# Graph attention on eight cores: the opening in halves, and one tile in two of the edge masks handed between ScalarE and VectorE by another schedule

### Which function is being tuned?

```python
h = x @ W.T + b_W                                   # x: 8192 x 128
e = (h @ a1)[:, None] + (h @ a2)[None, :] + b_a[0]  # 8192 x 8192
e = where(e > 0, e, 0.2 * e)
scores = where(adj > 0, e, -9e15)                   # adj: 8192 x 8192 int32
out = layernorm(x + softmax(scores, axis=1) @ h)
```

### What was edited?

- The first four tiles get an x transfer of their own (258 KB), column scores, scales and, by two tiles, products, high and low parts; the next four follow as a range of their own, with their x transfer behind the first pair's adjacency. Later x transfers move behind a later pair's.
- The first pair's signs, edges and masks are made tile by tile, and TensorE may start with tile 0 alone; ScalarE makes the sign of tile 1.
- In pairs 1 to 8 the next pair's edges are made after the pair's negative mask, product, low part and scores, and no longer between its positive and its negative mask.
- ScalarE's share of the edges (one tile of a pair) was in every odd pair from 5 to 31, 14 pairs. It is now in no pair below 8, in three pairs of four from 8 to 21, and in one of four later, 12 pairs. VectorE makes the other edges. Sums of squares on ScalarE are now behind pairs 3, 5, 7, 9, 23, 26, 29 and 31.
- Column scores run ten pairs ahead and no longer twelve. The last reduction of the sums of squares moves to the closing stage.

```diff
@@ -40,10 +40,11 @@
 PART_RING = 8
 FIRST = 2
 LAST = 6
-AHEAD = 12
+AHEAD = 10
 QUAD = 4
 PROD_RING = 2
-SHARED = 5
+EARLY_PAIRS = 8
+LATE_PAIR = 22
 EDGE = 0x38
 WORD = 0x01010101
...
@@ -187,32 +190,43 @@
 
 
         SCORES_AT = [[] for p in range(PAIRS)]
-        for t in range(GROUP, 2 * GROUP):
-            SCORES_AT[0].append(t)
-        for t in range(2 * GROUP, 4 * GROUP):
-            SCORES_AT[t // 4 - 3].append(t)
-        for t in range(4 * GROUP, TILES):
+        for n, at in enumerate([0, 1, 2, 3, 4, 5, 6, 8, 9]):
+            SCORES_AT[at] += range(QUAD * (n + 1), QUAD * (n + 2))
+        for t in range(5 * GROUP, TILES):
             SCORES_AT[t // PAIR - AHEAD].append(t)
 
-        X_AFTER = [0, 1, 3] + [g * PPG - AHEAD + 1 for g in range(4, GROUPS)]
-
-        SQUARES_AFTER = [3] + [g * PPG + 1 for g in range(1, GROUPS)]
-
-        PRODUCT_AT = {2: 2, 3: 3}
-        PRODUCT_AT.update({2 * q - 4: q for q in range(4, QUADS)})
-
-        HIGH_AT = {3: 2}
-        HIGH_AT.update({2 * q - 2: q for q in range(3, QUADS)})
-
-        SCALES_AT = {1: 1, 3: 2}
-        SCALES_AT.update({g * PPG - 5: g for g in range(3, GROUPS)})
-
-        FACTORS_AT = {1: 1, 3: 2}
-        FACTORS_AT.update({g * PPG - 6: g for g in range(3, GROUPS)})
+        RANGES = [(0, QUAD), (QUAD, GROUP)] + [(g * GROUP, (g + 1) * GROUP) for g in range(1, GROUPS)]
+
+        def range_of(q):
+
+            return q if q < 2 else q // 2 + 1
+
+        X_AFTER = {1: 2, 3: 3, 5: 4, 7: 5}
+        X_AFTER.update({(r - 1) * PPG - AHEAD - 1: r for r in range(6, GROUPS + 1)})
+
+        SQUARES_AT = {3: 0, 5: 1, 7: 2, 9: 3, 23: 4, 26: 5, 29: 6, 31: 7}
+
+        PRODUCT_AT = {1: 1, 3: 2, 4: 3, 6: 4, 7: 5}
+        PRODUCT_AT.update({2 * q - 4: q for q in range(6, QUADS)})
+
+        HIGH_AT = {2: 1, 4: 2, 5: 3, 7: 4, 8: 5}
+        HIGH_AT.update({2 * q - 2: q for q in range(6, QUADS)})
+
+        LOW_AT = {2: 1, 4: 2}
+        LOW_AT.update({2 * q - 1: q for q in range(3, QUADS)})
+
+        SCALES_AT = {1: 1, 3: 2, 5: 3, 7: 4}
+        SCALES_AT.update({(r - 1) * PPG - 5: r for r in range(5, GROUPS + 1)})
+
+        FACTORS_AT = SCALES_AT
 
         def on_scalar(p):
 
-            return p >= SHARED and p % 2 == 1
+            if p < EARLY_PAIRS:
+                return False
+            if p < LATE_PAIR:
+                return p % 4 > 0
+            return p % 4 == 1
 
         def act_edges_before(p):
 
...
@@ -245,8 +259,11 @@
         def _(sp):
             sp.dma_start(par[:, 0:EARLY], params[:, 0:EARLY]).then_inc(params_in, 16)
 
-            def x_load(g):
-                sp.dma_start(x_all[:, g * GROUP:(g + 1) * GROUP, :].rearrange("p t d -> p (t d)"), x_groups[g]).then_inc(x_in[g], 16)
+            def x_load(r):
+                lo, hi = RANGES[r]
+                g, at = lo // GROUP, lo % GROUP
+                sp.dma_start(x_all[:, lo:hi, :].rearrange("p t d -> p (t d)"),
+                             x_groups[g, :, at * DA:(at + hi - lo) * DA]).then_inc(x_in[r], 16)
 
             x_load(0)
             sp.dma_start(xt_own[:], x_t[:]).then_inc(xt_in, 16)
@@ -255,6 +272,7 @@
 
                     for k in range(PAIR):
                         sp.dma_start(adj_ring[:, 0, k * R:(k + 1) * R], adj_t[0, :, k * R:(k + 1) * R]).then_inc(first_in[k], 16)
+                    x_load(1)
                 else:
                     if p >= ADJ_RING:
 
...
             act.wait_ge(s1_sb, 2)
             act.wait_ge(consts, 4)
             for p in range(PAIRS):
                 if p >= 1:
-                    for k in range(PAIR):
-                        signs(p, k)
+                    signs(p, 0)
+                signs(p, 1)
                 if on_scalar(p):
                     shared_edges(p)
                 if p in FACTORS_AT:
                     column_factors(FACTORS_AT[p])
                 if p in HIGH_AT:
                     high_parts(HIGH_AT[p])
-                if p in SQUARES_AFTER:
-                    sum_of_squares(SQUARES_AFTER.index(p))
+                if p in SQUARES_AT:
+                    sum_of_squares(SQUARES_AT[p])
                 if p == PAIRS - 6:
 
                     act.wait_ge(late_in, 16)
...
@@ -502,19 +525,24 @@
             pe.wait_ge(e0_step, 2)
             pe.wait_ge(tops_done, 1)
             pe.wait_ge(w2_sb, 1)
-            pe.wait_ge(s1_col_step, 1)
             pe.wait_ge(index_sb, 1)
 
             def tile_ready(t):
                 p = t // PAIR
-                if t % PAIR == 0:
+                if t == 0:
+                    pe.wait_ge(first_neg, 1)
+                elif p == 0 or t % PAIR == 0:
                     pe.wait_ge(neg_done, p + 1)
-                if t % QUAD == 0:
-                    pe.wait_ge(lo_done, t // QUAD + 1)
+                if p < QUAD // PAIR:
+                    pe.wait_ge(first_lo, p + 1)
+                elif t % QUAD == 0:
+                    pe.wait_ge(lo_done, t // QUAD)
 
             for t in range(TILES - LAST):
                 tile_ready(t)
                 for b in range(BLOCKS):
+                    if t == 0 and b == 6:
+                        pe.wait_ge(s1_col_step, 1)
                     last = tile_sums(t, b)
                 if t % PAIR == PAIR - 1:
                     last.then_inc(pair_done, 1)
...
                     dve.wait_ge(tops_step, 3)
-                nc.vector.tensor_copy(x_all[:, some, D:DA].rearrange("p t a -> p (t a)"), tops[:, 4:5].to_broadcast([P, GROUP])).then_inc(top_col, 1)
+                nc.vector.tensor_copy(x_all[:, lo:hi, D:DA].rearrange("p t a -> p (t a)"), tops[:, 4:5].to_broadcast([P, hi - lo])).then_inc(top_col, 1)
                 dve.wait_ge(tops_done, 1)
-                dve.wait_ge(v_exp, 2 * (g + 1))
-                nc.vector.tensor_scalar(vk[:, :, some], v[:, :, some], tops[:, 5:6], W_TOP, ALU.mult, ALU.mult).then_inc(vk_done, 1)
+                dve.wait_ge(v_exp, 2 * (r + 1))
+                nc.vector.tensor_scalar(vk[:, :, lo:hi], v[:, :, lo:hi], tops[:, 5:6], W_TOP, ALU.mult, ALU.mult).then_inc(vk_done, 1)
+
+            def x_times_v(out, lo, hi):
+
+                return nc.vector.tensor_tensor(out, x_all[:, lo:hi, :].rearrange("p t (a d) -> p t a d", a=1).to_broadcast([P, hi - lo, 2, DA]),
+                                               vk[:, :, lo:hi].rearrange("p m (t a) -> p t m a", a=1).to_broadcast([P, hi - lo, 2, DA]),
+                                               ALU.mult)
+
+            def first_product(k):
+
+                lo, hi = k * PAIR, (k + 1) * PAIR
+                dve.wait_ge(top_col, 1)
+                dve.wait_ge(vk_done, 1)
+                x_times_v(prod[:, 0, lo:hi, :, :], lo, hi).then_inc(first_prod, 1)
 
             def product(q):
 
-                some = slice(q * QUAD, (q + 1) * QUAD)
-                dve.wait_ge(vk_done, q * QUAD // GROUP + 1)
-                if q >= PROD_RING:
-                    dve.wait_ge(lo_done, q - PROD_RING + 1)
-                nc.vector.tensor_tensor(prod[:, q % PROD_RING, :, :, :],
-                                        x_all[:, some, :].rearrange("p t (a d) -> p t a d", a=1).to_broadcast([P, QUAD, 2, DA]),
-                                        vk[:, :, some].rearrange("p m (t a) -> p t m a", a=1).to_broadcast([P, QUAD, 2, DA]),
-                                        ALU.mult).then_inc(prod_done, 1)
+                dve.wait_ge(vk_done, range_of(q) + 1)
+                if q == 2:
+                    dve.wait_ge(first_lo, 2)
+                elif q > 2:
+                    dve.wait_ge(lo_done, q - PROD_RING)
+                x_times_v(prod[:, q % PROD_RING, :, :, :], q * QUAD, (q + 1) * QUAD).then_inc(prod_done, 1)
+
+            def first_low_parts(k):
+
+                lo, hi = k * PAIR, (k + 1) * PAIR
+                dve.wait_ge(first_prod, k + 1)
+                dve.wait_ge(first_hi, k + 1)
+                nc.vector.tensor_tensor(parts[:, lo:hi, :, DA:PARTS], prod[:, 0, lo:hi, :, :], parts[:, lo:hi, :, 0:DA],
+                                        ALU.subtract).then_inc(first_lo, 1)
 
             def low_parts(q):
 
-                dve.wait_ge(prod_done, q + 1)
+                dve.wait_ge(prod_done, q)
                 if 2 * q >= PART_RING:
                     dve.wait_ge(pair_done, 2 * q + 2 - PART_RING)
-                dve.wait_ge(hi_done, q + 1)
+                dve.wait_ge(hi_done, q)
                 nc.vector.tensor_tensor(quad_parts(q, DA), prod[:, q % PROD_RING, :, :, :], quad_parts(q, 0), ALU.subtract).then_inc(lo_done, 1)
 
             def first_signs(k):
...
@@ -721,44 +773,58 @@
                 nc.vector.scalar_tensor_tensor(flags[:, 0:1], ranges[:, 5:6], HEADROOM * HEADROOM, ranges[:, 6:7], ALU.is_gt, ALU.max).then_inc(range_step, 1)
 
             column_scales(0)
-            product(0)
-            product(1)
-            low_parts(0)
-            first_edges(0)
-            first_edges(1)
-            dve.wait_ge(first_edge, PAIR)
-            dve.engine_nop().then_inc(edge_done, 1)
```

(127 more changed lines are left out.)

### What does the profiler show before the change?

The page is one execution under the profiler, slowest core; times in us unless marked ns, Lnnn a source line. Parts: engine busy times, 40 slices in busy tenths (PEclk is TensorE's granted clock), DMA queues, the critical chain, the costliest instruction groups (busy, mean ns, idle before and its releaser), DMA issues.

```text
span 156.1 us, 4166 instructions; the slowest of 8 cores (155.0 to 156.1 us)
## 1 busy us (share of the span) xinstructions
PE 137.1 (88%) x1614; PEld 122.7 (79%) x1614; DVE 140.5 (90%) x374; ACT 122.0 (78%) x167; POOL 1.1 (1%) x10
## 2 busy tenths in 40 slices
PE   5887199877879999999999999999999999999620
PEld 1564189777869988999999999999999999999420
DVE  4389969999999999999999999999999999767880
ACT  3119356089999999999989989999999999336660
POOL 2000000000000000000000000000000000000000
PEclk9999758999999999999999999999999999999985
DMA  4889998999999999999999999999999600000111
GB/s 50 244 195 392 312 336 278 353 325 343 311 342 317 352 344 307 317 342 328 318 315 339 338 342 338 329 344 334 332 321 327 252 38 0 4 2 2 48 50 50
DMA packets 7656, 39.87 MB, mean 255 GB/s; under 512 B 848, under 2 KB 2128, under 8 KB 3664
## 3 DMA queue, kind: packets, MB, share of 16 engines
q1 hardware_dynamic: 7632, 39.56, 77.5%
HBM read 39.03 MB, written 0.52 MB: 253 GB/s over the span
## 4 chain that ended last, share of the span: by engine, by line
PE 55%; DVE 19%; DMA 11%; issue 7%; SPq 3%; ACT 1%; DVEq 0%; ACTq 0%
PE psum L496 28%; PE psum L494 26%; DMA adj_ring<-adj_t 11%; DVE scrap L608 3%; DVE parts L651 3%; DVE prod L640 3%; DVE masks L671 2%; DVE masks L676 2%; DVE edge L666 1%; SPq L249 1%; DVE y L794 1%; SPq L257 1%; PE psum L528 1%; DVE stats L799 1%; ACT parts L341 1%
## 5 line engine op out<-in xcount | busy, mean ns | idle before, releaser
L494 PE MATMUL psum<-parts,masks 128*128 128x258 f16 x512 | 120.5, 276 | 8.2 <-DVE s_col L690 4.3
L496 PE MATMUL psum<-parts,masks 128*128 128x129 f16 x1024 | 120.5, 224 | 0.0
L496 PEld LDWEIGHTS psum<-parts,masks 128*128 128x128 fp8e4 x1024 | 101.2, 99 | 7.5
L333 ACT ACTIVATE sign<-s_row,s_neg 128x1024 int8<-128x1024 f32 x62 | 67.3, 1136 | 0.0
L494 PEld LDWEIGHTS psum<-parts,masks 128*128 128x128 fp8e4 x512 | 51.0, 100 | 10.0 <-DVE masks L676 5.0
L666 DVE TENSOR_SCALAR edge<-adj_ring 128x2048 uint8<-128x2048 int32 (+1 forms) x31 | 30.2, 974 | 1.8 <-DMA adj_ring<-adj_t 1.8
L671 DVE SCALAR_TENSOR_TENSOR masks<-edge,sign 128x512 uint32<-128x512 uint32 x32 | 21.8, 682 | 0.2 <-ACT edge L346 0.2
L676 DVE SCALAR_TENSOR_TENSOR masks<-edge,masks 128x512 uint32<-128x512 uint32 x32 | 21.8, 681 | 0.1
L651 DVE TENSOR_TENSOR parts<-prod,parts 128x1032 f16<-128x1032 f32 x16 | 19.6, 1222 | 0.1
L640 DVE TENSOR_TENSOR prod<-x_all,vk 128x1032 f32<-128x1032 f32 x16 | 19.5, 1223 | 0.0
L341 ACT CAST parts<-prod 128x1032 f16<-128x1032 f32 x16 | 16.9, 1056 | 2.9 <-DVE prod L640 2.7
(11 more groups left out here) (85 smaller groups left out, 61.7 us busy)
## 6 DMA issues: line engine op xcount, KB each, us to landing
adj_ring<-adj_t SPq DMA_DIRECT2D x31, 1024.0 KB, 25.7
x_all<-x_groups SPq DMA_DIRECT2D x8, 516.0 KB, 23.4
adj_ring<-adj_t SPq DMA_DIRECT2D x2, 512.0 KB, 10.5
xt_own<-x_t SPq DMA_DIRECT2D x1, 512.0 KB, 7.5
x_rows<-x_own SPq DMA_DIRECT2D x1, 512.0 KB, 26.6
out<-o SPq DMA_DIRECT2D x8, 64.0 KB, 1.6
par<-params SPq DMA_DIRECT2D x1, 128.0 KB, 26.6
par<-params SPq DMA_DIRECT2D x1, 66.0 KB, 2.6
```

The lines of the kernel that those rows point to most:

```text
L333: nc.scalar.activation(sign[:, p % SIGN_RING, k * R:(k + 1) * R], s1_row[:], ACT.Sign, bias=s2_neg[:, t:t + 1], scale=-1.0).then_inc(sign_ ...
L494: nc.tensor.matmul(acc_pos(b), mask(0), part(0, 0, PARTS), start=(t == 0), stop=(t == TILES - 1), skip_group_check=True)
L496: last = nc.tensor.matmul(acc_neg(b), mask(1), part(1, lo, lo + DA), start=False, stop=(t == TILES - 1 and lo > 0), skip_group_check=True)
```

### How long did it take before?

| | before |
|---|---|
| time, median of 3 runs | 158.0 us (157.09 to 158.64) |
| profiled execution: its own time | 157.93 us |
| profiled execution: span | 156.1 us |
| busy: TensorE, VectorE, ScalarE | 137.1, 140.5, 122.0 us |
| 16 to 20 us: TensorE busy, granted clock | 1.16 us, 0.72 |
| 20 to 24 us | 4.00 us, 0.50 |
| 32 to 36 us | 3.18 us, 1.00 |
| 36 to 40 us | 2.68 us, 1.00 |
| 60 to 80 us: TensorE busy, matmuls | 20.00 us, 264 |
| 60 to 80 us: VectorE, ScalarE busy | 20.00, 18.90 us |
| 131 to 142 us: TensorE busy | 11.00 us |
| SyncE's queue: adjacency, each pair | 1,024 KB, 31 issues and two halves |
| x, each group of eight tiles | 516 KB, 8 issues |
| data moved between 20 and 100 us | 278 to 353 GB/s in all slices |

### What did the forecast say?

The prediction took TensorE to bound the kernel once saturated from pair 9, with VectorE, and at the start also the DMA, setting the pace before: 158.0 - 2.7 + 0.2 for small new waits gave 155.5 us, range 153.8 to 157.6.

### What happened to the run time?

Run time went up by 1.4%.

The time rose from 158.1 us (median of 4 runs, 157.1 to 158.6) to 160.1 us (160.0 to 160.3). The ratio is 1.014, with a 95% interval of 1.010 to 1.018; it leaves out one of the four runs after, in which the cores of one die ran 1.6 us longer than the others. The profiled execution took 160.18 us with a span of 158.4 us on its slowest core.

A forecast was written before the change was run, and what follows sets the result against it.

The forecast's parts named there:

- the sign: Whole kernel: faster by over 1% at chance 0.70, within 1% 0.21, slower by over 1% 0.09.
- The opening: Kernel start: TensorE starts near 14.5 us instead of 18.8; pair 1's negative mask ends near 19.6 instead of 25.15.
- the earlier transfers: Ahead of pairs 2 to 5: one x transfer of 516 KB less brings their adjacency 1.6 us earlier.
- the cost of pairs 1 to 7 on VectorE: Before TensorE is saturated: about 4.5 us a pair on VectorE, more than TensorE's 3.64 us.
- 56.7 us for pair 9's mask: Where TensorE becomes saturated: pair 9's negative mask near 56.7 us against 59.45, about 2.7 us earlier.
- The head start: Lead from the opening and earlier transfers: mostly spent in pairs 1 to 7, about 2.7 us left at pair 9.
- TensorE should just stay fed: Pairs 9 to 21: VectorE needs about 3.6 us a pair, ScalarE about 3.5, so TensorE is kept supplied.
- the danger I named: Pairs 9 to 21: VectorE-ScalarE mutual waits lose 0.3 us each, 3.9 in all, ending near 159.3; slower by over 1%: 0.09.

### Why was the prediction wrong?

I predicted 155.5 us; the kernel takes 160.1 us, and the sign was wrong. The main cause of the outcome is that VectorE, which hands TensorE its masks, needs 35.8 us from pair 1's negative mask to pair 8's instead of 30.1 us (core 0), and this is more than the 4.8 us that the new opening gains. The largest single part is the new order, in which VectorE makes a pair's edges directly ahead of the mask that reads them: 1.9 us. Put alone into the kernel before, that order cost 2.0 us of its time.

1. **The opening gave nearly what was forecast.** I put TensorE's first tile near 14.5 us and pair 1's negative mask near 19.6 us. On the slowest core they came at 15.1 and 20.5 us, before the change at 18.8 and 25.1; on core 0 at 13.8 and 19.2. VectorE's wait for pair 2's transfer (0.8 to 1.5 us) is gone, so the earlier transfers did their part too.

2. **The step that failed is the cost of pairs 1 to 7 on VectorE.** The forecast gave each of these pairs about 4.5 us; 5.1 us were measured. The terms it lists (two masks of 0.6, edges 1.15, products and low parts 0.8 each, four scores 0.84) already add up to 4.8 us. The 5.7 us by which that stretch grew are about, from the start-to-start times of the two traces: 1.9 us from the order (0.31 us in each of six pairs, as pair 1's part lies ahead of its mask), 1.1 us for the two tiles of edges that ScalarE gave back, 1.1 us for pair 2's edges and 1.1 us for a product that used to be made ahead of pair 1's mask, and 0.4 us for the scales. The order was in the forecast with the price of instructions that don't depend on one another: 0.60 us for a mask and 1.15 us for edges. In the new order the edges stand directly ahead of the mask that reads them, and that mask directly ahead of the second one; then the steps are 1.32 and 0.73 us. The 0.73 us stood in the trace of before only in pairs 0 and 31, the 1.32 us nowhere. The same order put alone into the kernel before, in six pairs and without any added instruction, made it 2.0 us slower (157.8 to 159.8 us), and VectorE 1.6 us longer from pair 1 to pair 8. The forecast's terms also leave out the scales and the three small instructions of the row factors, and the longest stretch, pair 7 to 8, took 5.8 us. Stepping through the list, the forecast had 37.1 us from pair 1's mask to pair 9's; it was 39.5. With the 0.9 us that the opening missed on the slowest core, 56.7 us for pair 9's mask became 60.1.

 The Trainium skill, "VectorE: DVE Perf Modes", section "The DRAIN you can't avoid", says that a chain of eight VectorE copies takes equally long with a semaphore after each or only after the last. The traces here differ: from a mask to the next instruction it is 0.73 us if that one waits for the mask, and 0.60 us if it doesn't. For this kernel the measurement decides.

3. **The head start was mostly work put off.** The second product, pair 2's edges and eight column scores (0.21 us each, 1.7 us) were made before pair 1's mask. The product and the edges now come between pair 1 and pair 8, the eight scores behind pair 8. On an in-order engine that is busy all the time, TensorE's earlier start is then paid back in waits: 7.3 us for masks instead of 3.2 us on core 0, and 3.0 us for low parts instead of none.

4. **"TensorE should just stay fed" held from pair 9 to 21, and failed at the last pair.** On core 0 VectorE took 43.8 us for these twelve pairs (before 43.9), and TensorE waited once, 0.15 us for pair 11's mask. From pair 8 to 11 VectorE took 11.6 us instead of 11.2, with four more column scores and one tile of edges fewer. From pair 11 to pair 31 it took 67.4 us instead of 66.4: four more column scores and one more tile of edges, for 1.4 us, less smaller items. Before the change the last negative mask came 0.7 us sooner than TensorE needed it: ScalarE began to read TensorE's last block of sums 12.7 us after that mask's end, afterwards 12.0 us after it. Core 0 now waits 0.45 us for that mask. The end is 1.6 us later: 2.3 us of VectorE's delay less the 0.7 us of slack. As TensorE had no other wait in between, about 1.1 of the 1.6 us were there from pair 11 on.

5. **The time was near that of the danger I named, but by another mechanism, and so by coincidence.** I had named mutual waits of VectorE and ScalarE in pairs 9 to 21, with 159.3 us. In the changed kernel VectorE waits for ScalarE nowhere in the loop. The waits were hidden behind VectorE's own delay: as soon as the old order came back alone, 0.9 us of them appeared at pairs 10 and 11, a transfer cost 1.0 us more, and the kernel took 160.8 us. ScalarE's new share of the edges, put alone into the kernel before, cost 0.5 us (158.4 us).

How much each part bears: with the old order put back from pair 4 and ScalarE's old share of the edges below pair 12, and nothing else, the time fell from 160.1 to 159.1 us and the mean span of the eight cores from 157.1 to 156.1 us. That is about half of the 2.1 us by which the mean had risen. The other half isn't isolated. On cores that begin on time it is gone (the last block is read at 144.6 us, on core 0 of the kernel before at 144.5); on others VectorE begins 1.0 to 1.8 us later, and as it no longer waits for anything, it can't make that up. Those are the cores where TensorE runs the opening's matmuls slowest. The kernel before has such cores too: there the matmuls of the own scores end between 9.9 and 13.1 us. But ScalarE reads the own scores only from 12.0 us on, behind the first high part, and waits for them on no core. In the changed kernel it is ready for them at 8.6 us on core 0 and 9.2 us on core 5, and waits 0.57 and 1.24 us. So the halved opening exposes a lateness that was hidden; how much of the missing half this is, no run isolates. Three dummy matmuls instead of five in the opening didn't change it (160.2 us), nor did they with order and share put back (158.8 us). Why TensorE is slow there on some cores stays open.

### What carries over to other kernels?

On an in-order engine that is the pace, an independent instruction between a producer and its consumer is worth time: 0.3 us of VectorE a pair here, and 2.0 us of the kernel over six pairs. Price a moved instruction by its new neighbour, from a row in which that neighbour depends on it, and not by the group's usual step. An earlier start of the consumer is worth little when the engine that feeds it has the same list to work through. And when one engine is relieved, look for what stands just behind it before the gain is counted.

### What did the runs show of the hardware?

Five dummy matmuls of 512 columns took 1.24 us on five cores, 2.01 us on core 4 and 2.29 us on cores 5 and 7 in the same run, up to nearly twice as long, though the granted clock is shown as 1.00 for these first microseconds on all eight; the trace doesn't show why.

The granted clock can also halve in the middle of the kernel. In the kernel after, TensorE's longest wait is the one for low parts at 25 to 27 us, 2.4 us long on core 0; over 24 to 28 us the clock was 0.66 to 0.84 on seven cores and 1.00 on core 4. On cores 5, 6 and 7 it fell again after the longest wait for a mask (2.0 us, for pair 8). Windows of core 5 (us, then busy us of TensorE and its loads, VectorE, ScalarE, GpSimd, then the granted clock):

```profile
54.00:56.00 2.00, 0.36 (x6) 0.17 (x3) 1.97 (x7) 2.00 (x3) 0.00 (x0) 1.00 1.04 360
56.00:58.00 2.00, 1.69 (x19) 1.56 (x20) 2.00 (x9) 2.00 (x4) 0.00 (x0) 0.85 0.99 356
58.00:60.00 2.00, 2.00 (x17) 1.67 (x15) 2.00 (x8) 2.00 (x3) 0.00 (x0) 0.50 0.92 316
60.00:62.00 2.00, 2.00 (x24) 1.81 (x23) 2.00 (x11) 2.00 (x4) 0.00 (x0) 0.79 0.94 313
```

At 0.50 (1.2 GHz) it ran 17 matmuls in 2 us; core 0 at 1.00 (2.4 GHz) ran 30. Core 5's last block was read at 147.73 us, 1.66 us after core 0's, of which 1.3 us is its later start: the halved clock cost it a few tenths, since otherwise it would have waited for the last mask, as core 0 did (the block was read 12.4 us after that mask's end, on core 0 12.0 us). Cores 0 to 4 had the same 2.0 us wait and kept their clock, so the wait alone doesn't decide it.
